# Attention block on eight cores: weights laid out by the host, later loads moved back, the later rotations by VectorE

## The chip, the cores and the metric

The kernel runs on the 8 cores of one Trainium2 chip, one launch, each core on one sequence of the batch; the cores do not talk to each other. A core has TensorE (PE, with its weight loads PEld), VectorE (DVE), ScalarE (ACT), GpSimd (POOL) and SyncE (SP), which here issues every DMA. Times are device microseconds of the slowest core.

## The reference

Input x is 8 x 1024 x 512, float32; each core has one 1024 x 512 slice. What is computed:

```python
xn = layernorm(x)
q = (xn @ wq) as 32 heads of 16;  k, v = (xn @ wk), (xn @ wv) as 8 heads of 16
q, k = rope(q), rope(k)       # pairs (even, odd): e*cos - o*sin, e*sin + o*cos
scores = q @ k.T / 4, causal; probs = softmax(scores)    # 4 query heads share one k, v head
s = (probs @ v) @ wo
g = silu(xn @ (weight * scale_weight[:, None]).T + bias)
out = x + s * g
```

All of it is float32. The rotations use tables of cos and sin over the 1024 positions.

## The kernel before, in words

**Tiles.** The 1024 rows are 8 tiles (T 0 to 7) of 128, in two halves. Each tile is normalised (LN: statistics, NORM: the subtraction and scaling; GpSimd computes rstd in between), turned by TensorE (`("T", t)`) and copied to `xn_T`. Projections are jobs of four chunks `("C", job, c)` that accumulate in one PSUM bank: `("E", half, i)` and `("O", half, i)` give the even and odd components of 16 query heads each, `("K", half)` the keys, `("V", half)` the values, `("F", t)` the gate of one tile, `("W", t)`, `("WP", t)`, `("WF", t)` the output projection.

**Rotation, splitting, stacking.** The scores are computed in bfloat16 from three parts of each operand. A projected tile m (0 and 3: keys of the two halves; 1, 2, 4, 5: queries) is rotated, its high part is copied by ScalarE (`("PART", m, 0)`, line 1110), the rest is subtracted (`("SPLIT", m, 0)`, line 550), once more for part 1, and the three parts are stored in HBM (`("STORE", m)`, line 579). They are loaded again, stacked, as `k_stack` (`KFIRST`, `KLOAD`, line 592) and, for step s, `q_stack` (`("QLOAD", s)`, line 612). `KEDGE` and `QEDGE` load the rows that carry the causal mask. Tiles 0 and 1 are rotated by VectorE straight from the projection's bank (`rope_banks`, lines 531 to 543); tiles 2 to 5 are first copied out by ScalarE (`EVAC`, lines 1095 and 1098) and rotated by GpSimd in three pieces (`rope_step`, lines 503 to 515).

**Steps and slots.** There are 16 steps (8 key heads, two query halves), each with four query heads. A step has two passes. `("A", s, i)` computes row-wise scores, of which VectorE takes the maxima (line 899); GpSimd splits these in three (`("S", s)`, lines 1181 to 1187), TensorE turns them (`("M", s)`, line 809), VectorE copies them to `m_rows` (line 912), and SP copies them into `q_stack` with three small DMAs (`("MLOAD", s)`, line 619). Then the second pass runs: a slot z is one step and one tile of 128 keys, with four blocks of scores (`("ST", z, h)`, line 837), which need MLOAD of their step, four exponentials (line 1157), a mask by GpSimd where the tile lies on the diagonal (line 1242), and `("PV", z)` two slots later (line 867). 96 slots in all; step 0 has slots 0 to 3, step 1 slots 4 to 7.

**What sets the order.** All is written out ahead. `PROLOGUE` is TensorE's order before slot 0. `FILL` spreads the later projections over the slots: K 1 ends in slot 3, E 1 0 in 6, O 1 0 in 8, E 1 1 in 11, O 1 1 in 14, V 1 in 18, F 4 to 7 by 31. `A_SLOTS` spreads the maxima pass at an even rate of columns. `ACT_SIDE`, `DVE_SIDE`, `POOL_SIDE` and `SP_SIDE` hold what the other engines do in each slot beside their regular work; each engine works its list in order, and waits on semaphores. On VectorE `run` does the slot's reductions and puts one side operation after each. `place_banks` gives each piece one of four PSUM banks by estimated costs.

**The prologue before.** SP loads x 0 to 3, the first half of wq (as stored, into the `probs` buffer), wv, wk, x 4 to 7, the two rotation tables, the second half of wq, scale_weight and the gate's weight (line 663, into `probs`). ScalarE rearranges wq and wk into `w_qk`, five copies (lines 1063 and 1070), and scales the gate's weight (`SCALE`, line 1114); TensorE turns that (`("WT", t)`, line 822) and VectorE copies it to `w_f` (line 920). After the first stores and loads SP issues, still ahead of slot 0's own list, the second halves of the two tables (lines 674 and 677) and wo in eight DMAs (line 681). The last gate of the first half, `("G", 3)`, stands on GpSimd in slot 1, ahead of `("S", 1)`.

Of the kernel before, what the change touches and what calls it, by code (L numbers as in the profile page):

```python
# [216 lines left out]
SA_AT = {o: n for n, o in enumerate(o for o in ORDER if o[0] in ("T", "WT", "A", "M") and o not in ACT_T)}  # L217
# [3 lines left out]
TURNED_JOBS = [("E", 0, 0), ("O", 0, 0), ("K", 0)]  # L221
# [54 lines left out]
IN_PARTS = (0, 1)  # L276
for m in (3, 4, 5):
    for job in TILE_JOBS[m]:
        ACT_SIDE[JOB_END[job] + 1].append(("EVAC", job))
# [43 lines left out]
def build(nc, x, wq, wk, wv, wo, wf, wscale, wbias, rope_q, rope_k, edge_q, edge_k, out):  # L323
    with ExitStack() as ctx:
# [237 lines left out]
        def _(sp):  # L562
            def side(name):
# [746 lines left out]
```

## Time and profile before

| | |
|---|---|
| median of 3 runs | 352.37 us (350.96 to 352.67) |
| the profiled execution, its own time | 350.77 us |
| its slowest core's span (core 2) | 348.6 us |
| spans of the 8 cores | 340.0 to 348.6 us |
| busy share PE, DVE, ACT, POOL | 92%, 71%, 59%, 38% |
| TensorE's mean granted clock | 0.975 to 0.990 of full speed |
| read from HBM, written | 16.90 MB, 6.03 MB |
| largest loads | weight of the gate 1024 KB; wo 8 x 128 KB; a half of wq, or of the query table, 512 KB; wk, wv, bias and a half of the key table 256 KB each |

A busy share is an average over stages with different limits. Matmuls are pipelined, so a busy PE is not PE at its peak. A time of an execution is some microseconds more than its slowest core's span.

### The profile page before, as it was taken

What the parts mean: (1) busy time and instruction counts of PE and PEld (TensorE: products, weight loads), DVE (VectorE), ACT (ScalarE), POOL (GpSimd) and SP (SyncE); (2) the same over time, 40 slices, a digit from 0 to 9 for tenths busy, and PEclk for the clock granted to TensorE, in tenths of its full rate; (3) what the DMA queues carried; (4) which work ended last, traced back from release to release, by engine and by line L of the source; (5) the groups of instructions that cost most, each with busy time, mean ns of one, the idle gap of its engine ahead of it and who ended that gap; (6) DMA issues with size and microseconds to landing.
All of it is one profiled execution on the core that took longest, in us unless ns stands there. A gap on an engine that the chain in (4) does not pass through costs nothing.

```text
span 347.3 us, 13494 instructions; the slowest of 8 cores (340.0 to 348.6 us)
## 1 busy us (share of the span) xinstructions
PE 320.2 (92%) x5894; PEld 180.7 (52%) x5894; DVE 248.1 (71%) x452; ACT 205.3 (59%) x446; POOL 132.5 (38%) x205
## 2 busy tenths in 40 slices
PE   6799879973899899999999999999999999999993
PEld 5644634642467567555454555556545554544440
DVE  4557564752477877799899886887999999940126
ACT  2426112630457565757579576476787879698950
POOL 4110835550377898931321222321322121213342
PEclk9999998988899999999999999999999999999999
DMA  7952685599002503421030020120000000000003
GB/s 191 295 170 76 137 156 147 154 225 129 4 15 59 122 4 126 114 97 48 3 96 3 5 80 2 38 77 3 32 6 2 6 2 5 3 3 2 2 2 121
DMA packets 16783, 23.98 MB, mean 69 GB/s; under 512 B 3902, under 2 KB 10934, under 8 KB 16630
## 3 DMA queue, kind: packets, MB, share of 16 engines
q1 hardware_dynamic: 16726, 23.14, 26.0%
q8 instruction: 46, 0.75, 0.9%
q14 instruction: 11, 0.09, 0.1%
HBM read 16.90 MB, written 6.03 MB: 66 GB/s over the span
## 4 chain that ended last, share of the span: by engine, by line
PE 65%; POOL 8%; issue 7%; ACT 6%; DVE 5%; DMA 5%; SPq 3%; DVEq 0%; POOLq 0%; ACTq 0%
PE pp L694 21%; PE st L694 15%; PE o_ps L867 14%; PE pp L793 6%; ACT probs L1157 5%; PE pp L699 3%; DMA w_v<-L_attn_wv 2%; DVE mp L899 2%; DMA bias_bc<-L_ffn_bias 2%; PE pp L739 2%; POOL probs L1242 2%; POOL ev L509 1%; PE pp L798 1%; SPq L579 1%; PE pp L816 1%
## 5 line engine op out<-in xcount | busy, mean ns | idle before, releaser
L1157 ACT ACTIVATE probs<-st 128x512 f32<-128x512 f32 (+3 forms) x384 | 168.4, 495 | 85.1 <-PE st L694 83.1
L899 DVE TENSOR_REDUCE mp<-pp 128x1 f32<-128x512 f32 (+3 forms) x297 | 181.3, 652 | 43.7 <-PE pp L798 33.1
L694 PE MATMUL st<-q_stack,k_stack 99*32 99x512 bf16 (+3 forms) x1536 | 133.9, 328 | 7.7 <-DMA q_stack<-m_rows 5.3
L1242 POOL TENSOR_SCALAR_AFFINE_SELECT probs<-probs 128x512 f32<-128x512 f32 x64 | 40.7, 636 | 112.1 <-ACT probs L1157 112.1
L694 PEld LDWEIGHTS st<-q_stack,k_stack 99*32 99x32 bf16 x1536 | 55.1, 97 | 49.4 <-ACT probs L1157 27.6
L867 PE MATMUL o_ps<-probs,v_ones 128*32 128x512 f32 (+3 forms) x704 | 74.4, 483 | 0.0
L793 PE MATMUL pp<-k_stack,q_stack 96*32 96x352 bf16 (+11 forms) x916 | 67.8, 279 | 0.8 <-ACT v_ones L1085 0.4
L694 PE MATMUL pp<-k_stack,q_stack 96*32 96x512 bf16 x512 | 52.4, 381 | 0.4
L798 PE MATMUL pp<-k_stack,q_stack 128*32 128x128 bf16 (+1 forms) x976 | 51.8, 202 | 0.0
L793 PEld LDWEIGHTS pp<-k_stack,q_stack 96*32 96x32 bf16 x916 | 33.6, 97 | 26.3 <-issue 12.3
L798 PEld LDWEIGHTS pp<-k_stack,q_stack 128*32 128x32 bf16 x976 | 33.4, 98 | 18.2 <-issue 14.0
L694 PE MATMUL pp<-w_f,xn_T 128*32 128x512 f32 x224 | 32.7, 609 | 1.9 <-issue 1.6
L694 PE MATMUL pp<-w_o,a_T 128*32 128x512 f32 x256 | 33.3, 593 | 0.2 <-DVE gate L1002 0.2
L867 PEld LDWEIGHTS o_ps<-probs,v_ones 128*32 128x32 f32 x704 | 24.2, 110 | 5.0
L694 PEld LDWEIGHTS pp<-k_stack,q_stack 96*32 96x32 bf16 x512 | 16.6, 95 | 17.6 <-DVE mp L899 7.5
L472 POOL TENSOR_TENSOR a_pair<-xn,r_sum 128x256 f32<-128x256 f32 x15 | 9.3, 622 | 25.2 <-DVE r_sum L963 25.2
L694 PE MATMUL pp<-xn_T,w_qk 128*32 128x512 f32 x128 | 18.8, 621 | 0.0
L1110 ACT CAST parts<-ev 128x1024 bf16<-128x1024 f32 (+1 forms) x12 | 10.7, 900 | 10.3 <-DVE ev L542 7.4
L1124 ACT ACTIVATE gate<-y_f 128x512 f32<-128x512 f32 x8 | 5.0, 629 | 18.7 <-DVE y_f L985 18.7
L699 PE MATMUL pp<-xn_T,w_qk 128*128 128x512 f32 x32 | 15.0, 625 | 0.0
L956 DVE STREAM_TRANSPOSE xn<-o_sb 128x512 f32<-128x512 f32 (+1 forms) x17 | 11.4, 671 | 4.8 <-ACT o_sb L1132 4.7
L1002 DVE SCALAR_TENSOR_TENSOR y_f<-pp,gate 128x512 f32<-128x512 f32 x3 | 2.1, 692 | 17.6 <-PE pp L694 17.6
(96 smaller groups left out, 291.4 us busy)
## 6 DMA issues: line engine op xcount, KB each, us to landing
q_stack<-q_parts SPq DMA_DIRECT2D x16, 192.0 KB, 3.4
q_parts<-parts SPq DMA_DIRECT2D x3, 768.0 KB, 4.9
x_t<-x SPq DMA_DIRECT2D x8, 256.0 KB, 6.7
q_stack<-q_parts SPq DMA_DIRECT2D x16, 128.0 KB, 3.1
out<-x_t SPq DMA_DIRECT2D x8, 256.0 KB, 2.1
probs<-L_attn_wq SPq DMA_DIRECT2D x2, 512.0 KB, 8.6
cos_sin<-rope_q SPq DMA_DIRECT2D x2, 512.0 KB, 6.6
probs<-L_ffn_weight SPq DMA_DIRECT2D x1, 1024.0 KB, 12.8
```

What stands on the lines that cost most here:

```text
L472: queue.tensor_tensor(blocks(a_pair[:, pair % 2, :], cols)[:, :, side * HD:(side + 1) * HD], blocks(o_t[:, n % 2, :], cols)[:, :, 0:HD], r ...
L694: mm = nc.tensor.matmul(to[j:j + 32, :], stationary[:, j:j + 32], moving, start=start, stop=stop)
L699: return nc.tensor.matmul(to, stationary, moving, start=start, stop=stop)
L739: mm = nc.tensor.matmul(pp[half * KROWS + j:half * KROWS + j + STRIP, bank, e * KCOLS:(e + 1) * KCOLS], w_qk[:, i, 4, e * KROWS + j:e * KR ...
L793: nc.tensor.matmul(to[j:j + STRIP, 0:own], q_stack[0:DATA_ROWS, n % QBUF, one], k_stack[0:DATA_ROWS, first // HALF, g, 0:own], start=True, ...
L798: mm = nc.tensor.matmul(to[j:j + STRIP, own:width], q_stack[:, n % QBUF, one], k_stack[:, first // HALF, g, None, own:own + STRIP].to_broa ...
L867: mm = nc.tensor.matmul(o_ps[32 * h:32 * h + 32, first:first + n], v_ones[:, kt, s % KV, :], probs[:, z % PBUF, h, 0:n], start=(kt == 0), ...
L899: nc.vector.tensor_reduce(mp[:, n % 2, h:h + heads, column], got[:, 0:heads * width].rearrange("p (h k) -> p h k", h=heads), AX.X, ALU.max ...
L956: nc.vector.transpose(o_t[:, n % 2, cols], o_sb[:, n % 2, cols]).then_inc(o_turned, 1)
L1110: nc.scalar.copy(parts[:, n % 2, part, :, cols], ev[:, n % 2, :, cols]).then_inc(part_copied[n], 1)
L1157: nc.scalar.activation(probs[:, z % PBUF, h, 0:n], st[:, unit % ST_BANKS, 0:n], ACT.Exp).then_inc(exp_done, 1)
L1242: nc.gpsimd.affine_select(out=probs[:, z % PBUF, :, 0:P], in_=probs[:, z % PBUF, :, 0:P], pattern=[[0, R], [1, P]], compare_op=ALU.is_ge, ...
```

## The change

The host permutes wq and wk to the order in which `w_qk` holds them, one contiguous 256 KB block for each of its five tiles; wo to the order of `w_o`'s partitions; and transposes the gate's weight. SP loads all of these directly. scale_weight is broadcast over the partitions (256 KB), and VectorE multiplies `w_f` by it. The weight transposes (`WT`), their copies, `place_weights` and ScalarE's `SCALE` are gone. The order of loads, of TensorE's prologue and of VectorE's first operations changes; T 3 is copied by ScalarE in place of VectorE; M 0 comes two F chunks later.

The second halves of the tables and wo go back: the key table behind STORE 2, the query table with QEDGE 5 and QLOAD 5 to slot 3, wo in four DMAs of 256 KB to slots 11, 14, 17 and 20. `("G", 3)` goes from slot 1 to slot 2.

Tiles 3, 4 and 5 are rotated by VectorE from the banks (`TURN`, with `rope_banks`): tile 3 in slot 4, tile 4's halves in slots 7 and 9, tile 5's in slots 12 and 15. Their parts, splits and stores come two slots earlier.

```diff
-DVE_T = (2, 3)
-W_ORDER = (0, 1, 4, 2, 3)
+DVE_T = (2,)
-A0_CHUNKS, M0_AT = 6, 8
+A0_CHUNKS, M0_AT = 6, 10
-PROLOGUE = ([("T", 0), ("T", 1), ("T", 2), _v[0], ("T", 3), _v[1]]
-            + projection([("E", 0, 0), ("O", 0, 0), ("K", 0), ("E", 0, 1), ("O", 0, 1)]) + _v[2:]
-            + [("WT", t) for t in range(HT)] + projection([("F", 0)])
+PROLOGUE = ([("T", t) for t in range(HT)] + _v[:1]
+            + projection([("E", 0, 0), ("O", 0, 0), ("K", 0), ("E", 0, 1), ("O", 0, 1)]) + _v[1:]
+            + projection([("F", 0)])
...
-TURNED_JOBS = [("E", 0, 0), ("O", 0, 0), ("K", 0)]
+TURNED_JOBS = [("E", 0, 0), ("O", 0, 0), ("K", 0), ("K", 1)] + [(e, 1, i) for e in "EO" for i in range(2)]
...
+TURNS = (1, 0, 3, 4, 5)
 for m in (3, 4, 5):
     for job in TILE_JOBS[m]:
-        ACT_SIDE[JOB_END[job] + 1].append(("EVAC", job))
+        DVE_SIDE[JOB_END[job] + 1] += [("TURN", m, odd) for odd in ((0, 1) if m == 3 else ("EO".index(job[0]),))]
     r = JOB_END[TILE_JOBS[m][-1]] + 1
-    POOL_SIDE[r] += [("ROPE", m, 0)]
-    POOL_SIDE[r + 1] += [("ROPE", m, 1)]
-    POOL_SIDE[r + 2] += [("ROPE", m, 2)]
...
+    for part in range(2):
+        ACT_SIDE[r + 1 + part].append(("PART", m, part))
+        POOL_SIDE[r + 1 + part] += [("SPLIT", m, part)]
+    STORE_SLOT[m] = r + 4
+    SP_SIDE[r + 4] += [("STORE", m)] + ([("KLOAD", 1)] if m == 3 else [])
...
-POOL_SIDE[1].append(("G", HT - 1))
+POOL_SIDE[2].append(("G", HT - 1))
...
+SP_SIDE[3] += [("TABLE", 0), ("QEDGE", QBUF - 1), ("QLOAD", QBUF - 1)]
+for c in range(NC):
+    SP_SIDE[Q_DONE + 2 + 3 * c].append(("WO", c))
...
         def rope_banks(eng, m, odd):
...
+            cols, b, hf, i = tile_columns(m), m % 2, m // 3, m % 3
+            table, job = (cos_sin, ("EO"[odd], hf, i - 1)) if i else (cos_sin_k, ("K", hf))
...
+                eng.wait_ge(table_loaded[0 if i else 1], 16 * (hf + 1))
+                if m != TURNS[0]:
+                    last = TURNS[TURNS.index(m) - 1]
+                    eng.wait_ge(roped[last], roped_count(last))
+                if hf:
+                    eng.wait_ge(split[m - 2], 2)
...
+                elif kind == "TABLE":
+                    for m in ((1, 2) if n == 0 else (0,)):
+                        sp.wait_ge(roped[m], roped_count(m))
+                    table, rows = (cos_sin_k, rope_k) if n else (cos_sin, rope_q)
+                    sp.dma_start(table[:, :, :], rows[1]).then_inc(table_loaded[n], 16)
+                elif kind == "WO":
+                    sp.dma_start(w_o[:, n, :], wo[n]).then_inc(wo_loaded, 16)
...
+            load_tile(0)
             sp.dma_start(w_v[:, :, :], wv.rearrange("(p c) n -> p c n", c=NC)).then_inc(wv_loaded, 16)
-            sp.dma_start(raw_k, wk.rearrange("(p c) n -> p c n", c=NC)).then_inc(wk_loaded, 16)
-            for t in range(HT, NT):
-                load_x(t)
+            load_tile(1)
+            load_x(HT)
+            load_x(HT + 1)
             sp.dma_start(cos_sin[:, :, :], rope_q[0]).then_inc(table_loaded[0], 16)
+            load_tile(4)
             sp.dma_start(cos_sin_k[:, :, :], rope_k[0]).then_inc(table_loaded[1], 16)
...
+            load_x(HT + 2)
+            load_x(HT + 3)
+            load_tile(2)
+            load_tile(3)
+            sp.dma_start(w_f[:, :, :], wf.rearrange("(p c) n -> p c n", c=NC)).then_inc(wf_loaded, 16)
+            sp.dma_start(scale_bc[:, :], wscale.rearrange("(a n) -> a n", a=1).to_broadcast([P, D])).then_inc(
+                wf_loaded, 16)
...
+            for name in ([("KEDGE", 0), ("QEDGE", 0), ("STORE", 1, 0), ("STORE", 0, 0), ("STORE", 0, 1), ("STORE", 1, 1),
+                          ("STORE", 0, 2), ("STORE", 1, 2), ("KFIRST", 0, (2,)), ("KFIRST", 0, (1,)), ("QLOAD", 0, (0, 1)),
+                          ("KFIRST", 0, (0,)), ("QLOAD", 0, (2,)), ("BIAS", 0), ("KEDGE", 1), ("QEDGE", 1), ("KLOAD", 0)]
                          + [("QLOAD", s) for s in range(1, 4)]
-                         + [("MLOAD", 0), ("QEDGE", 2), ("QEDGE", 3), ("STORE", 2), ("QEDGE", 4), ("QEDGE", 5),
-                            ("QLOAD", 4), ("QLOAD", 5)]):
+                         + [("MLOAD", 0), ("QEDGE", 2), ("QEDGE", 3), ("STORE", 2), ("TABLE", 1), ("QEDGE", 4),
+                            ("QLOAD", 4)]):
                 side(name)
...
+                elif kind == "SCALE":
+                    if n == 0:
+                        dve.wait_ge(wf_loaded, 32)
+                    nc.vector.tensor_tensor(w_f[:, n, :], w_f[:, n, :], scale_bc[:, :], ALU.mult).then_inc(wf_scaled, 1)
...
+            for name in [("LN", 0), ("LN", 1), ("NORM", 0), ("LN", 2), ("NORM", 1), ("LN", 3), ("NORM", 2), ("NORM", 3)]:
+                side(name)
+            run([("T", 2)], [("LN", HT), ("LN", HT + 1)])
+            rope_banks(dve, 1, 0)
...
-                run(SLOTS[z], sorted(first + DVE_SIDE[z], key=lambda n: n[0] not in ("Y", "W", "WP")))
+                run(SLOTS[z], sorted(first + DVE_SIDE[z], key=lambda n: n[0] not in ("Y", "W", "WP", "TURN")))
...
+def laid_out(w):
...
+    q_tiles = wq.reshape(P, NC, 2, 2 * KV, KV, 2).transpose(2, 5, 0, 1, 4, 3).reshape(4, P, NC, P)
+    k_tile = wk.reshape(P, NC, KV, KV, 2).transpose(0, 1, 4, 3, 2).reshape(1, P, NC, P)
+    wo_rows = wo.reshape(NC, 2, R, HD, D).transpose(0, 2, 1, 3, 4).reshape(NC, P, D)
+    laid = {"wqk": np.concatenate([q_tiles, k_tile]), "wv": wv, "wo": wo_rows, "wf": wf.T, "scale": scale, "bias": bias}
```

## Rows read from the trace of the kernel before

**Rows 1.** Spans and mean granted TensorE clock of three cores.
```profile
...
core 2: 348.6 us, clock 0.980
...
core 5: 340.0 us, clock 0.985
...
core 7: 346.0 us, clock 0.990
```

**Rows 2.** Stretches, cores 2, 5, 7: length, PE, PEld, DVE, ACT, POOL busy, clock.
```profile
70.36:94.28 23.92, 15.12 (x286) 8.73 (x282) 7.26 (x13) 5.46 (x14) 5.82 (x11) 0.79 0.66 114
...
70.35:85.63 15.28, 11.43 (x286) 7.75 (x282) 7.26 (x13) 5.35 (x15) 5.83 (x11) 1.00 0.69 142
...
72.27:91.41 19.14, 13.00 (x286) 7.97 (x282) 7.27 (x13) 5.46 (x15) 5.83 (x11) 0.91 0.60 113
```

**Rows 3.** Waits, core 2, 77 to 90 us: total, times, longest us.
```profile
PE st L694 <- DMA q_stack<-m_rows: 6.4, 1, 6.4
```

**Rows 4.** Timeline of SP's DMA issues, core 2: start, us, what.
```profile
70.58 0.42 SPq L674 DMA_DIRECT2D cos_sin_k<-rope_k  x1
...
72.62 3.99 SPq L681 DMA_DIRECT2D w_o<-L_attn_wo  x8
76.65 1.79 SPq L619 DMA_DIRECT2D q_stack<-m_rows  x3
```

**Rows 5.** Chain of waits, core 2, before slot 3: start, us, what.
```profile
72.55 1.26 POOL gate L1206
73.81 0.15 POOL m_parts L1181
```

**Rows 6.** Chain of waits (first row) and timeline (the rest), core 2, prologue.
```profile
3.40 8.35 DMA w_v<-L_attn_wv
...
10.85 0.55 DVE L940 TENSOR_SCALAR xn<-x_t,mean_var,rstd 128x512 f32<-128x512 f32 x1 [0.66 <-POOL rstd L1170]
...
11.88 2.05 PE L699 MATMUL pp<-w_v,xn_T 128*128 128x128 f32 x8 [0.79 <-DMA w_v<-L_attn_wv]
...
13.72 1.06 PE L816 MATMUL pp<-ident,xn 128*128 128x128 f32 x4
...
16.29 4.01 PE L699 MATMUL pp<-xn_T,w_qk 128*128 128x512 f32 x8
...
37.43 1.23 PE L822 MATMUL pp<-ident,probs 128*128 128x128 f32 x8 [0.30 <-DVE w_f L920]
...
38.49 3.60 PE L699 MATMUL pp<-w_f,xn_T 128*128 128x512 f32 x8
```

**Rows 7.** Timeline, core 2: the bias, its issue and who waits for it.
```profile
40.29 0.58 SPq L629 DMA_DIRECT2D bias_bc<-L_ffn_bias  x1
...
46.47 0.69 DVE L985 TENSOR_TENSOR y_f<-pp,bias_bc 128x512 f32<-128x512 f32 x1 [2.79 <-DMA bias_bc<-L_ffn_bias]
```

**Rows 8.** Groups by line and shape, GpSimd, core 2: busy us, mean ns, idle before.
```profile
L509 POOL TENSOR_TENSOR ev<-ev,cos_sin 128x1024 f32<-128x1024 f32 x3 | 7.1, 2367 | 0.1
```

**Rows 9.** Timeline, core 2: rotations by VectorE from the banks.
```profile
20.41 0.69 DVE L531 TENSOR_TENSOR ev<-pp,cos_sin 128x512 f32<-128x512 f32 x1 [0.87 <-PE pp L699]
...
23.77 0.69 DVE L535 TENSOR_TENSOR turn<-pp,cos_sin 128x512 f32<-128x512 f32 x1 [2.08 <-PE pp L699]
...
25.89 0.69 DVE L542 TENSOR_TENSOR ev<-turn 128x512 f32<-128x512 f32 x1
...
27.49 0.42 DVE L531 TENSOR_TENSOR ev<-pp,cos_sin_k 128x256 f32<-128x256 f32 x1 [0.91 <-PE pp L739]
...
29.47 0.43 DVE L542 TENSOR_TENSOR ev<-turn 128x256 f32<-128x256 f32 x1
```

**Rows 10.** Stretches of core 5: slots 4-15, 16-20 and 21-35; columns as in Rows 2.
```profile
81.80:122.67 40.87, 38.48 (x963) 25.75 (x954) 29.89 (x55) 25.84 (x61) 30.13 (x46) 1.00 0.21 48
122.67:139.38 16.71, 15.50 (x432) 11.29 (x423) 11.83 (x22) 11.53 (x25) 15.52 (x18) 1.00 0.43 116
139.38:182.06 42.68, 41.81 (x848) 21.02 (x839) 40.73 (x75) 28.60 (x69) 12.33 (x26) 1.00 0.20 54
```

More of the change, by code:

```diff
@@ L213 @@
 ORDER = PROLOGUE + [o for ops in SLOTS for o in ops] + TAIL
-SA_AT = {o: n for n, o in enumerate(o for o in ORDER if o[0] in ("T", "WT", "A", "M") and o not in ACT_T)}
+SA_AT = {o: n for n, o in enumerate(o for o in ORDER if o[0] in ("T", "A", "M") and o not in ACT_T)}
 TURNED = {o: n for n, o in enumerate(ACT_T)}
@@ L348, in build @@
         w_f = sb("w_f", [P, NC, D])
-        scale_c = sb("scale_c", [P, NC])
+        scale_bc = sb("scale_bc", [P, D])
         bias_bc = sb("bias_bc", [P, D])
@@ L661, in _ @@
-            with nc.allow_non_contiguous_dma(reason="512 scales, once"):
-                sp.dma_start(scale_c[:, :], wscale.rearrange("(c p) -> p c", p=P)).then_inc(wf_loaded, 16)
-            sp.dma_start(raw_f, wf.rearrange("(c p) n -> p c n", p=P)).then_inc(wf_loaded, 16)
-            for name in ([("KEDGE", 0), ("QEDGE", 0), ("STORE", 1, 0), ("STORE", 0, 0), ("STORE", 1, 1), ("KFIRST", 0, (2,)),
-                          ("QLOAD", 0, (0,)), ("STORE", 0, 1), ("STORE", 1, 2), ("STORE", 0, 2), ("KFIRST", 0, (1,)),
-                          ("QLOAD", 0, (1, 2)), ("KFIRST", 0, (0,)), ("BIAS", 0), ("KEDGE", 1), ("QEDGE", 1), ("KLOAD", 0)]
+            load_x(HT + 2)
@@ L745, in chunk @@
                     if start:
-                        pe.wait_ge(w_placed, W_ORDER.index(tile) + 1)
-                    mm = times(pp[:, bank, :], w_qk[:, c, tile, :], xn_T[:, c, :], start, stop)
+                        pe.wait_ge(w_qk_loaded[tile], 16)
+                    mm = times(pp[:, bank, :], w_qk[:, tile, c, :], xn_T[:, c, :], start, stop)
                 else:
@@ L1013, in run @@
                     side(name)
-            for t in range(0, HT, 2):
-                side(("LN", t))
-                side(("LN", t + 1, 0))
-                side(("NORM", t))
-                side(("LN", t + 1, 1))
-                side(("NORM", t + 1))
-            run([("T", 2), ("T", 3)], [])
-            for t in range(HT, NT):
-                side(("LN", t))
-            for m in (1, 0):
-                for odd in range(2):
-                    rope_banks(dve, m, odd)
-            for name in [("SPLIT", 1, 0), ("SPLIT", 0, 0), ("SPLIT", 1, 1), ("SPLIT", 0, 1)]:
+            for name in [("LN", 0), ("LN", 1), ("NORM", 0), ("LN", 2), ("NORM", 1), ("LN", 3), ("NORM", 2), ("NORM", 3)]:
+                side(name)
+            run([("T", 2)], [("LN", HT), ("LN", HT + 1)])
+            rope_banks(dve, 1, 0)
+            for t in range(HT + 2, NT):
+                side(("LN", t))
+            rope_banks(dve, 1, 1)
+            for odd in range(2):
+                rope_banks(dve, 0, odd)
+            for name in ([("SPLIT", 1, 0), ("SPLIT", 0, 0), ("SPLIT", 0, 1), ("SPLIT", 1, 1)]
+                         + [("SCALE", c) for c in range(NC)]):
                 side(name)
-            run([("WT", t) for t in range(HT)], [])
             for name in [("NORM", 4), ("NORM", 5)]:
@@ L1298 @@
     args = [nc.dram_tensor("x", (S, D), F32, kind="ExternalInput").ap()]
-    shared = {name: np.ascontiguousarray(inputs[name]) for name in _WEIGHTS}
+    shared = laid_out({name: np.asarray(inputs[name]) for name in _WEIGHTS})
     shared["rope_q"] = rope_table(P // (HD // 2)) * np.float32(HD ** -0.5)
```

101 lines of the change are left out of this document (23 added, 78 removed).

## The prediction

> **What bounds the kernel now.** I read the cores' spans first [rows 1]: 340.0 us on the quickest core, 348.6 on the slowest, at nearly one mean clock, so something differs between cores by 8 us that the program does not. The profiled execution took 350.77 us, 2.2 us more than its slowest core's span; the median of the three runs shown is 352.37, 1.6 us above the profiled one.
>
> A view by stretches finds the difference [rows 2]. The main loop has 96 slots of four score blocks and four exponentials; I cut where a slot's first exponential starts. Slots 2 to 4 take 15.28 us on core 5, 23.92 on core 2, 19.14 on core 7. On core 5 TensorE is busy 11.43 us of them at clock 1.00, the work in these slots without stalls. On core 2 it is 15.12 us busy because the granted clock is 0.79 (a mix of the 2.4 and 1.2 GHz levels), after an idle stretch.
>
> The waits name the stall [rows 3]: 6.4 us of TensorE for q_stack<-m_rows, the row maxima that step 1's first scores need. SP's list of issues says why it is late [rows 4]: the three small maxima DMAs are issued from 76.65 us, right behind the key table (70.58), the query table and eight w_o loads (72.62 to 76.6), 256 + 512 + 1024 KB, and land only when the scores start, near 88 us. So the stall is a backlog of loads that nobody needs yet.
>
> Just before it the chain of waits passes through GpSimd [rows 5]: the last gate operation at 72.55 us for 1.26 and its partner ahead of it, and only then, at 73.81, the split of the maxima. In the prologue the chain starts with w_v, 8.35 us from issue to landing [rows 6]; TensorE waits for it in front of tile 3's transposes, and the first query projection begins at 16.29 us. Later SP issues stores and loads one behind another, the bias only at 40.29 us; VectorE awaits its landing until 46.47 before it reduces further maxima [rows 7].
>
> **The change, part by part.**
>
> *Start.* The weights come in order, 256 KB per tile, so ScalarE's five rearranging copies go; w_v stands behind 1.25 MB instead of 1.5 MB, and V's first chunk stands behind T3. Tile 3 is normalised at 10.85 us now [rows 6]; the new order of LN and NORM fills VectorE's waits for rstd (the row's 0.66 us, twice), which brings that to about 9.7 us. It ends at 10.2 (0.55 long); then T3 for its 1.06 us, V chunk 0 for its 2.05, and the query projection starts near 13.4 us in place of 16.29: -2.9. V chunk 1 moves behind, which is counted below.
>
> *Behind it.* Four weight transposes (rows' 1.23 us per two, plus the waits between) go, 2.5 us in all, V chunk 1 (1.0 us at the full clock) comes in: -1.5 net, so the first F projection would end 4.4 us earlier than at 38.49 + 3.60 = 42.1, at 37.7 [rows 6]. It needs w_f scaled: VectorE does four 512-column multiplications in place of four copies of the same length, after the splits, by about 33.7 us, before F starts at 34.1. If that cover fails, it costs what VectorE is late, at most the 2.7 us of the four.
>
> *SP's chain.* Rotation and splits follow the projections, -2.9. ScalarE has no scaling between the parts, and SP issues all stores before it waits for a landing: I take 1.3 us more, two issues of 0.6 us that now fall into the wait. So bias and all loads behind it go out 4.2 us earlier. TensorE's 4.4 and SP's 4.2 agree: I take -4.0 for the start of slot 0. Bounds: -2.0, if the same DMA backlog (the same bytes plus 256 KB for scale_bc) sets the landing of step 1's queries, and -5.5, if also the two F chunks put ahead of M 0 fill an idle stretch.
>
> *Slots 2 to 4.* The last gate goes to slot 2, behind step 1's maxima: its two operations, 1.26 us each, leave the chain in front of 73.81, -2.5 us [rows 5]. What is late next is the last reduction of the maxima, which ends about a gate operation's time earlier. In front of MLOAD 1 SP now has QLOAD 4 and one 256 KB table issued near 59 us; the query table, QEDGE 5 and QLOAD 5 come behind it in slot 3, w_o in four loads in slots 11 to 20, hidden by 17 slots until W. The wait goes, and with it the lower clock: 15.28 - 11.43 = 3.9 us on core 5, 12.5 on core 2, 7.7 on core 7, the 2.5 us included. Lower bound of the gain: 2.5 us on each; no gain above the TensorE time of 11.43 is possible.
>
> *Keys' and queries' later rotations.* Off GpSimd come three steps per tile, the longest 2.37 us [rows 8], and five ScalarE copies. VectorE gets, by the prologue's rows [rows 9], 20.41 to 21.7 for an even half (1.3), 23.77 to 26.58 for an odd one (2.8), 27.49 to 29.90 for the keys (2.4): 2.4 + 2 x 4.1 = 10.6 us, all within slots 4 to 15. There, on core 5, VectorE is busy 29.89 of 40.87 us [rows 10]: 40.5 with the addition, the whole stretch. Where it is busiest, in slots 21 to 35, it reaches 40.73 of 42.68 us, 95%. 40.5 / 0.95 = 42.6: +1.8 us. Slots 16 to 20 take 16.71 us with GpSimd 15.52 busy; without the last tile's rotation five slots cost five times the 42.68 / 15 = 2.85 of the next stretch, 14.2: -2.5. Sum -0.7; I take -0.5, since the odd half's four operations are not interleaved with reductions, and TensorE has two banks for maxima meanwhile. Bounds: -5.3 (VectorE's 29.89 + 11.83 + 10.6 = 52.3 is all that is left of 57.6 us) and +10.6 (each added microsecond on the path, no relief from GpSimd). The new waits on VectorE (table landed, projection made, earlier tile done) have maxima reductions queued behind them, and TensorE waits for those; projection and table are ready a slot or more before.
>
> One cost stands in no row: the two combining operations per tile read two SBUF operands, and in the prologue GpSimd was idle beside them. The Trainium skill, page "SBUF — State Buffer", section "Who interferes with whom", says that a VectorE instruction with two SBUF inputs and a GpSimd one that reads SBUF exclude each other for their whole length. No run yet shows it here; it would speak against this part. As a mechanism of this kernel, six combinings may each stand behind a running GpSimd split; by the bounds, nothing or the 2.37 us of the longest neighbour each, 0 to 14 us. I take the low end: GpSimd is busy 30.13 of 40.87 us in slots 4 to 15 [rows 10], and some 19 once 11 us of rotations are gone, so half the time nothing runs beside them.
>
> *Sum.* Core 2: 348.6 - 4.0 - 12.5 - 0.5 = 331.6. Core 5: 340.0 - 4.0 - 3.9 - 0.5 = 331.6. Core 7: 346.0 - 4.0 - 7.7 - 0.5 = 333.8, the slowest of the three, since its slot 0 starts late and stays so. With 2.2 us around the span: 336.0 against the profiled 350.77. The median of the runs lay 1.6 higher; I forecast between the two, 337.0 us.
>
> **Rivals.**
> 1. The wait moves. MLOAD 2, needed at slot 8, has the query table, QEDGE 5, QLOAD 5 and QLOAD 6 before it, 1.4 MB issued from slot 3. The old backlog of 1.8 MB cost 10.0 us on core 2 (12.5 less 2.5). For it: as many bytes on one queue. Against it: five slots, some 17 us, lie between. Or MLOAD 1 is late for another reason than the loads. Either gives back 6 to 8 us: 344.
> 2. VectorE is the bound and TensorE follows it, by half to all of the 10.6 us: 342 to 348, taken as 345. For it: 99% of the stretch would be asked of VectorE, where 95% is the most it shows over many slots. Against it: what is late in slot 15 can be made up in slots 16 to 20, where VectorE is busy 11.83 of 16.71 us.
> 3. The combinings wait for GpSimd, by the mechanism told above: six times 1.2 us, half the bound, 344.
> 4. Slower. A rotation at the head of VectorE's queue holds the reductions so long that TensorE idles and its clock falls, as at the maxima wait: 10.0 us for a wait row of 6.4. There are five such visits in slots 4 to 15. From two of them on (20 us) the 15 us gained are gone; three give 337 + 30 = 367. Against it: the longest visit is 2.8 us, below half the 6.4, and a projection is complete before its visit.
> 5. More gain: the start at -5.5 and the rotations at -3: 333.
>
> **How the numbers follow.** Forecast 337 (332 to 341) has 0.58, rival 5 0.12, rival 1 0.10, rival 2 0.10, rival 3 0.05, rival 4 0.03, and 0.02 is left for no change. The range from 329 to 346 leaves out rival 4, no change and the far part of 2. A measurement of this kernel tells 0.5% (1.8 us) from no change. All cases but two are faster by more than that: faster 0.95, same 0.02, slower 0.03.
>
> **What would show it.** Right: the first query projection at 13 to 14 us; slot 0 four us earlier on each core; no TensorE wait for q_stack<-m_rows above 1 us and clock 1.00 in slots 2 to 4, 11 to 12 us long; all cores within 6 us of each other; slots 4 to 15 some 42 us with VectorE about 95% busy, slots 16 to 20 near 14. Wrong: a maxima wait at slot 8 (rival 1); slots 4 to 15 above 46 us (rival 2); combinings longer than 0.69 us or started late beside a GpSimd split (rival 3); a clock below 1.00 behind a rotation (rival 4). The forecast falls as a whole if slots 2 to 4 still take over 15 us on the slowest core.

## The result: 340.1 us, 0.968 of the kernel before

The changed kernel takes 340.12 us (median of 10 runs, 339.7 to 341.05), the kernel before 351.85 us in the same series: a ratio of 0.9678, 95% interval 0.9655 to 0.970. The forecast was 337.0 us, range 329 to 346. The profiled execution of the changed kernel took 340.61 us.

In some executions part of the chip runs at a lower granted clock whatever the kernel; comparisons leave those executions and cores out, so of the first four experiments I read cores 4 to 7 alone (there the kernel before had a mean span of 345.8 us, the changed kernel in its own series 336.3, 0.972), and of two later ones the cores that are named.

Spans of the changed kernel, to be read against [rows 1]:

```profile
...
core 2: 337.1 us, clock 0.979
...
core 4: 338.5 us, clock 0.984
...
core 7: 334.9 us, clock 0.990
```

The cores now lie within 3.6 us of each other (8.6 before). Where the time went, cut as in the prediction at the first exponential of a slot; mean and extremes over the eight cores of either trace, in us. Slot 4 stands in two rows, as in the prediction: before, it takes 5.6 us on the mean, at the lower clock that the late maxima leave behind, and 3.8 on core 5, so 1.8 of the 42.7 us are no work of slots 4 to 15. The forecast's first two entries are worked out from the mean before, the others are the prediction's:

| stretch | before | after | forecast |
|---|---|---|---|
| start of slot 0 | 62.5 (60.1 to 65.7) | 58.1 (57.4 to 59.0) | 58.5 (-4.0) |
| slots 0 and 1 | 6.6 | 6.9 | 6.6 (no term) |
| slots 2 to 4 | 21.8 (15.3 to 25.5) | 11.3 (11.0 to 11.5) | 11.43 |
| slots 4 to 15 | 42.7 (40.9 to 43.6) | 47.5 (46.2 to 49.0) | 42.6 |
| slots 16 to 20 | 17.0 | 16.1 (15.2 to 16.9) | 14.2 |
| slots 21 to 35 | 42.7 | 42.7 | |
| slots 36 to 95 and the end | 158.0 | 157.7 | |

The view by stretches of the changed kernel, core 2: slots 2 to 4, 4 to 15, slot 9 alone, 16 to 20, 21 to 35; columns as in [rows 2]:

```profile
65.32:76.73 11.41, 11.21 (x286) 7.33 (x282) 8.62 (x18) 4.88 (x13) 5.85 (x10) 1.00 0.41 83
72.91:121.62 48.71, 41.06 (x960) 26.53 (x952) 39.42 (x73) 23.82 (x56) 19.18 (x35) 0.93 0.42 100
90.57:98.20 7.63, 5.00 (x95) 2.66 (x86) 5.27 (x10) 2.36 (x6) 1.08 (x2) 0.78 0.77 160
121.62:136.84 15.22, 15.15 (x434) 11.54 (x430) 11.56 (x22) 11.23 (x25) 9.00 (x16) 0.99 0.44 105
136.84:179.52 42.68, 41.81 (x848) 21.52 (x839) 40.72 (x75) 28.60 (x69) 11.57 (x23) 1.00 0.17 46
```

Slots 2 to 4 are as forecast: 11.2 of 11.4 us busy, clock 1.00. The second row is the surprise. VectorE has 39.42 us of work in 48.71, far from full, GpSimd's is down to 19.18 us (30.13 in [rows 10]), and yet the stretch is longer than before, at clock 0.93. The third row finds the place: slot 9 alone takes 7.63 us at clock 0.78. Before, on the same core, it was

```profile
108.23:111.50 3.27, 3.27 (x90) 2.55 (x85) 2.45 (x6) 2.76 (x8) 1.78 (x3) 1.00 0.03 5
```

TensorE's waits in it, then VectorE's timeline there (start, us, engine, line, operation, idle time before):

```profile
PE pp L794 <- DVE mp L894: 2.6, 1, 2.6
```

```profile
90.35 1.29 DVE L894 TENSOR_REDUCE mp<-pp 128x1 f32<-128x512 f32 x2 [0.19 <-PE pp L799]
91.56 0.68 DVE L532 TENSOR_TENSOR turn<-pp,cos_sin 128x512 f32<-128x512 f32 x1
92.15 0.68 DVE L533 TENSOR_TENSOR ev<-pp,cos_sin 128x512 f32<-128x512 f32 x1
92.94 0.69 DVE L536 TENSOR_TENSOR ev<-ev 128x512 f32<-128x512 f32 x1
93.67 0.69 DVE L539 TENSOR_TENSOR ev<-turn 128x512 f32<-128x512 f32 x1
94.27 0.68 DVE L894 TENSOR_REDUCE mp<-pp 128x2 f32<-128x512 f32 x1
```

The odd half's four operations stand in a row from 91.56 to 94.27 us. The reduction behind them frees the bank that TensorE's next maxima need, so TensorE waits 2.6 us. Slot 15 shows the same with a wait of 3.1 us (7.3 us long, 3.1 before). Core 3 has slot 9 with the same wait of 2.6 us, but the clock stays up:

```profile
91.04:97.25 6.21, 3.58 (x93) 2.26 (x84) 5.16 (x10) 2.36 (x5) 1.09 (x2) 1.00 0.89 173
```

TensorE is busy 3.58 us there and 5.00 us on core 2, for the same matmuls. So a visit costs by its wait first (6.21 us instead of 3.26), and by the clock on top of it. In slots 9 and 10 the clock falls on four of the eight cores: together they take 9.2 us without the fall and 10.6 to 10.9 with it. Behind slot 15, with the wait of 3.1 us, it falls on all eight, and part of the fall stands in slot 16 (4.1 us at clock 0.89 on core 4).

### The profile page after: what moved, and what is told of

It reads as the page before. It is cut to its first block, busy times and chain, and to the rows that moved or that the text cites. A ratio compares the mean times of both kernels' runs of the same rounds, so it can differ in the third digit from the quotient of the medians.

```text
span 338.5 us, 13447 instructions; the slowest of 8 cores (334.9 to 338.5 us)
## 1 busy us (share of the span) xinstructions
PE 314.7 (93%) x5878; PEld 177.9 (53%) x5878; DVE 260.1 (77%) x469; ACT 195.9 (58%) x433; POOL 115.9 (34%) x190
## 4 chain that ended last, share of the span: by engine, by line
PE 74%; DVE 11%; ACT 5%; issue 4%; DMA 3%; SPq 2%; DVEq 0%; ACTq 0%
PE pp L695 26%; PE st L695 17%; PE o_ps L862 16%; PE pp L794 7%; DVE mp L894 4%; ACT probs L1124 4%; PE pp L700 3%; PE pp L799 1%; PE pp L740 1%; DMA q_stack<-q_parts 1%; SPq L576 1%; DMA x_t<-x 1%; PE pp L817 1%; DVE gate L998 1%; PE pp L857 1%
## 5 line engine op out<-in xcount | busy, mean ns | idle before, releaser
L1209 POOL TENSOR_SCALAR_AFFINE_SELECT probs<-probs 128x512 f32<-128x512 f32 x64 | 40.9, 639 | 127.6 <-ACT probs L1124 127.4
L695 PEld LDWEIGHTS st<-q_stack,k_stack 99*32 99x32 bf16 x1536 | 55.9, 97 | 41.7 <-ACT probs L1124 25.9
L794 PE MATMUL pp<-k_stack,q_stack 96*32 96x352 bf16 (+9 forms) x916 | 66.2, 277 | 7.3 <-DVE mp L894 7.1
L799 PEld LDWEIGHTS pp<-k_stack,q_stack 128*32 128x32 bf16 x976 | 32.6, 98 | 18.8 <-issue 14.5
L695 PE MATMUL pp<-w_f,xn_T 128*32 128x512 f32 x224 | 31.6, 617 | 1.3 <-issue 1.3
L1087 ACT CAST parts<-ev 128x1024 bf16<-128x1024 f32 (+1 forms) x12 | 10.7, 898 | 15.2 <-DVE ev L539 13.4
L952 DVE STREAM_TRANSPOSE xn<-o_sb 128x512 f32<-128x512 f32 (+1 forms) x17 | 11.4, 670 | 4.8 <-ACT o_sb L1104 4.7
## 6 DMA issues: line engine op xcount, KB each, us to landing
w_qk<-wqk SPq DMA_DIRECT2D x5, 256.0 KB, 10.9
w_f<-wf SPq DMA_DIRECT2D x1, 1024.0 KB, 11.5
```

The costliest lines, as they stand in the source:

```text
L695: mm = nc.tensor.matmul(to[j:j + 32, :], stationary[:, j:j + 32], moving, start=start, stop=stop)
L794: nc.tensor.matmul(to[j:j + STRIP, 0:own], q_stack[0:DATA_ROWS, n % QBUF, one], k_stack[0:DATA_ROWS, first // HALF, g, 0:own], start=True, ...
L799: mm = nc.tensor.matmul(to[j:j + STRIP, own:width], q_stack[:, n % QBUF, one], k_stack[:, first // HALF, g, None, own:own + STRIP].to_broa ...
L952: nc.vector.transpose(o_t[:, n % 2, cols], o_sb[:, n % 2, cols]).then_inc(o_turned, 1)
L1087: nc.scalar.copy(parts[:, n % 2, part, :, cols], ev[:, n % 2, :, cols]).then_inc(part_copied[n], 1)
L1209: nc.gpsimd.affine_select(out=probs[:, z % PBUF, :, 0:P], in_=probs[:, z % PBUF, :, 0:P], pattern=[[0, R], [1, P]], compare_op=ALU.is_ge, ...
```

## The experiments

Two theories of the 5 us. *Blocked queue*: the order of VectorE's operations is at fault, four in a row. *Load* (rival 2 of the prediction): VectorE's added work costs its time wherever it stands. The first four kernels part them, and price the loads' move. In all diffs TURN is one visit of VectorE's rotation; a fourth entry says which of its operations are meant.

**One operation to a gap, spread over three slots.**

```
-        DVE_SIDE[JOB_END[job] + 1] += [("TURN", m, odd) for odd in ...]
+        DVE_SIDE[JOB_END[job] + 1] += [("TURN", m, odd, k) for odd in ... for k in range(2)]
+    DVE_SIDE[r + 1].append(("TURN", m, 1, 2))      # subtract
+    DVE_SIDE[r + 2].append(("TURN", m, 1, 3))      # add
```

> The changed kernel with VectorE's rotations of tiles 3 to 5 cut up: each product goes into a gap of its own between two reductions, the subtraction follows one slot later, the addition two slots later, the parts three and four slots later (the store at r + 6, as in the kernel before). The same operations and the same VectorE busy time, in another order. Theory (the queue is blocked: the odd half's four operations stand in a row at the head of VectorE's queue, PE waits 2.6 and 3.1 us for the reduction behind them and its clock falls): slots 9 and 15 come back from 6.3 and 7.1 us to about 3.5, slots 4 to 15 take 42 to 43.5 us instead of 46.2 to 49.0, the ratio to the kernel before is 0.953 to 0.958 (about 336 us). Rival (VectorE's load is the bound: the added 8.5 us of work between slots 4 and 16 cost their time wherever they stand): slots 4 to 15 stay at 45.5 us or more, the ratio at 0.965 to 0.970.

Slots 9 and 15 take 3.95 and 3.98 us, slots 4 to 15 41.69 us on each of the four cores, mean span 331.1 us over six runs (0.957 of 345.8). The same operations, the same VectorE work, 5.6 us less than the 47.3 that these cores take in the changed kernel: as the cause of the 5 us, the load theory falls. One cost shows elsewhere. Parts, splits and store stand two slots later here, and core 7 waits in slot 19 for its queries: slots 16 to 20 take 19.6 us there, 15.8 to 16.7 on the other three:

```profile
PE pp L703 <- DMA q_stack<-q_parts: 2.5, 1, 2.5
```

**One operation to a gap, all in one slot.** As above with r and r in place of r + 1 and r + 2; parts and store stay where the change put them.

> The changed kernel with the odd half's four operations still in one slot, but one to a gap, behind one reduction each; parts and store as in the changed kernel. Theory (blocked queue): a single operation of 0.7 us in a gap holds a reduction up by no more than the PE's spare; slots 9 and 15 take about 4 us each, slots 4 to 15 43 to 44.5 us, the ratio 0.956 to 0.961. Rival (load of the slot: 5.3 us of VectorE work in a slot of some 3.2 us cannot fit, in whatever order): slots 9 and 15 stay at 5 us or more each, slots 4 to 15 at 45 us or more, the ratio at 0.964 or above.

Mean span 329.8 us over nine runs (0.954 of 345.8). VectorE's timeline in slot 9, and in the second block core 4's slots 4 to 15, slot 9 and slots 16 to 20 (columns as in [rows 2]):

```profile
92.94 0.68 DVE L537 TENSOR_TENSOR turn<-pp,cos_sin 128x512 f32<-128x512 f32 x1
93.53 0.68 DVE L902 TENSOR_REDUCE mp<-pp 128x2 f32<-128x512 f32 x1
94.13 0.68 DVE L539 TENSOR_TENSOR ev<-pp,cos_sin 128x512 f32<-128x512 f32 x1
94.73 0.27 DVE L915 CAST m_rows<-pp 48x128 bf16<-48x128 f32 x1
94.93 0.68 DVE L543 TENSOR_TENSOR ev<-ev 128x512 f32<-128x512 f32 x1
```

```profile
74.08:115.56 41.48, 38.43 (x963) 24.98 (x954) 37.24 (x71) 23.89 (x56) 19.08 (x35) 1.00 0.46 110
91.95:96.05 4.10, 3.59 (x95) 2.25 (x86) 4.10 (x9) 2.37 (x6) 1.10 (x2) 1.00 0.86 184
115.56:130.58 15.02, 14.95 (x433) 11.41 (x424) 12.52 (x24) 11.16 (x25) 9.26 (x17) 1.00 0.48 137
```

Reductions and rotation alternate, VectorE is busy all of slot 9's 4.10 us, and the clock is 1.00. So the load is not free either: with the order mended, slot 9 is as long as VectorE's work in it, 0.8 us more than before. Slots 4 to 15 beat the expectation (41.5 instead of 43 to 44.5), and with the early store slots 16 to 20 take 15.0 us on every core.

**Rotation by GpSimd again.** TURNED_JOBS, the EVAC, ROPE, PART, SPLIT and STORE entries of tiles 3 to 5 as in the kernel before; all else changed.

> The changed kernel with tiles 3 to 5 copied out of their banks by ScalarE and rotated by GpSimd again, as in the kernel before; start, loads and gate stay changed. It says what that part of the change is worth by itself. Theory: slots 4 to 15 go back to the 40.9 to 43.6 us of the kernel before, slots 16 to 20 to 16.7 to 17.8, together 2.5 to 4 us less than in the changed kernel: ratio 0.956 to 0.961. If the rotation by VectorE brings a net gain (GpSimd's stall in slot 12, 5.9 us, gone): ratio 0.970 or above.

Slots 4 to 15 take 41.3 us (41.0 to 41.7, slot 4 at the full clock), slots 16 to 20 16.9 us, mean span 331.7 us (0.959). As the change was written, its rotation part *lost* some 5 us (63.6 against 58.2 us for slots 4 to 20); one to a gap it gains 1.7 (56.5 us). The gain lies in slots 16 to 20 (15.0 us instead of 16.9; slot 18 takes 2.4 instead of 5.1). In slots 4 to 15 the two are level, 41.5 and 41.3 us: slot 12 takes 3.0 us instead of 5.9, but slots 9, 11, 14 and 15 are 0.6 to 0.8 us longer each. GpSimd's timeline in slot 12, then ScalarE's:

```profile
100.77 1.28 POOL L510 TENSOR_TENSOR ev<-ev 128x512 f32<-128x512 f32 x1
102.12 1.28 POOL L513 TENSOR_TENSOR ev<-turn 128x512 f32<-128x512 f32 x1
```

```profile
103.44 1.04 ACT L1091 CAST parts<-ev 128x1024 bf16<-128x1024 f32 x1 [1.82 <-POOL ev L513]
104.39 1.24 ACT L1128 ACTIVATE probs<-st 128x384 f32<-128x384 f32 x3
```

It is a blocked queue too, one engine further on: ScalarE's copy of the high part waits 1.8 us for the last rotation step, the next exponentials stand behind that copy, and TensorE waits 1.2 us for them.

**Loads before slot 0 again.**

```
-  ("STORE", 2), ("TABLE", 1), ("QEDGE", 4), ("QLOAD", 4)
+  ("STORE", 2), ("QEDGE", 4), ("QEDGE", 5), ("QLOAD", 4), ("QLOAD", 5), ("TABLE", 1), ("TABLE", 0), ("WO", 0..3)
-SP_SIDE[3] += [("TABLE", 0), ("QEDGE", QBUF - 1), ("QLOAD", QBUF - 1)]   (and the WO loop)
```

> The changed kernel with the second tables, the output weights, QEDGE 5 and QLOAD 5 issued before slot 0 again, as in the kernel before (the output weights still in four transfers). Theory (SP stands in these issues and waits, MLOAD 1 and so m_rows comes late; slots 2 to 4 took 15.3 to 25.5 us): slots 2 to 4 go from 11.0 to 11.5 us to 15 to 22 us, the ratio to 0.985 to 1.0. Rival (what held slots 2 to 4 was the late gate G 3 or the lower start, not SP): slots 2 to 4 stay under 13 us, the ratio at or below 0.975.

Slots 2 to 4 take 20.6 us (18.3 to 22.2), mean span 345.3 us (0.999 of 345.8), 9.0 us more than with the move. Without the loads' move the changed kernel gains nothing. TensorE's wait and SP's issues, core 4:

```profile
PE st L693 <- DMA q_stack<-m_rows: 8.2, 1, 8.2
```

```profile
67.65 0.36 SPq L627 DMA_DIRECT2D cos_sin<-rope_q  x1
68.05 2.37 SPq L629 DMA_DIRECT2D w_o<-wo  x4
70.47 3.01 SPq L613 DMA_DIRECT2D q_stack<-m_rows  x3
```

It is the picture of [rows 3, 4], in four w_o loads instead of eight. In the changed kernel (core 2) the maxima go out with the key table, QEDGE 4 and QLOAD 4 ahead (256, 128 and 384 KB), the last of them issued by 64.3 us:

```profile
68.45 2.77 SPq L616 DMA_DIRECT2D q_stack<-m_rows  x3
71.32 0.53 SPq L630 DMA_DIRECT2D cos_sin<-rope_q  x1
```

**The loads' move alone, on the kernel before.** The same places in SP's list, w_o as eight transfers.

> The kernel before with nothing changed but the late loads: the second tables, QEDGE 5 and QLOAD 5 and the output weights leave the list ahead of slot 0 and go to the places that the changed kernel gives them (the output weights still as eight transfers, two to a place). Theory: slots 2 to 4 fall from 15.3 to 25.5 us to 11.4 plus the 2.5 us that the forecast gave to gate G 3 in slot 1, so 13.5 to 14.2 us on every core; slot 0 starts where it did (60 to 66 us); slots 4 to 20 as in the kernel before. A ratio of 0.975 to 0.985. Rival (the late loads pay only with the shorter start, since the transfers of the start themselves hold m_rows): slots 2 to 4 above 15 us, ratio 0.99 or more.

The profiled execution took 346.33 us; there is no ratio, and the trace is what is read. Slot 0 starts at 63.2 us on the mean (62.5 before), so the move doesn't touch the start. Slots 2 to 4 take 14.8 us instead of 21.8: -7.0 on the mean. That is a little over the expected 13.5 to 14.2: two cores show 13.6 to 13.8, six 15.1 to 15.3. What is left above 11.4 has a name, PE pp L813 <- POOL m_parts L1191, 2.4 us on core 0, the gate's. The mean span falls by less than 7.0 us, from 345.6 to 340.5: slot 0 starts 0.8 us later, and slots 5 to 15 and 16 to 20 give back 0.8 and 0.4 us. And the cores still lie 8.7 us apart (335.8 to 344.5), with slot 0 starting between 59.8 and 66.1 us: the late maxima were not the only difference between cores.

**Gate G 3 in slot 1.** On the one-to-a-gap version, `POOL_SIDE[2]` back to `POOL_SIDE[1]`.

> The one-by-one version (b_same_slot) with gate G 3 back in slot 1 on GpSimd, ahead of slot 2's masks. The forecast gave this 2.5 us: slots 2 to 4 take 13.5 to 14.2 us instead of 11.4 to 11.8, the ratio 0.963 to 0.966. Rival (in the kernel before, GpSimd waited in slot 3 for nothing but m_rows; the gate is hidden): slots 2 to 4 at 11.4 to 12 us.

Slots 2 to 4 take 14.4 us (13.6 to 15.2), ratio 0.9614 (0.9555 to 0.9672). The chain of waits of core 0 ahead of slot 3's scores:

```profile
65.28 1.25 POOL gate L1178
66.53 0.07 issue
66.60 1.26 POOL gate L1181
67.86 0.15 POOL m_parts L1156
...
69.01 0.23 PE pp L818 x2
```

Four cores show 13.6 us and four 15.2: about the forecast's 2.5 us, and on half of the cores 1.6 us more. That is the clock again. Slot 2 on core 0 and on core 1, where TensorE waits the same 2.4 us:

```profile
64.41:70.60 6.19, 3.77 (x98) 2.36 (x94) 2.20 (x5) 1.49 (x5) 4.55 (x8) 1.00 0.22 65
```

```profile
65.91:73.35 7.44, 5.01 (x92) 3.11 (x88) 2.24 (x5) 1.49 (x5) 4.54 (x8) 0.81 0.19 55
```

The version it was made from takes 11.6 us (four cores), so the gate is worth 2.8 us on the mean. The loads' 7.0 and the gate's 2.8 us make up most of the 10.5 us of slots 2 to 4.

**Two and two.** Both products in one gap, subtraction and addition in the next.

> The changed kernel with the odd half's four operations in two pairs: the two products in one gap, the subtraction and the addition in the next, all in the same slot. Between four in a row (slots 9 and 15: 6.3 and 6.9 us) and one by one (4.1 and 4.0 us). Theory: PE stands still once VectorE's block is longer than what PE has in hand; a pair holds a reduction up by 1.4 us instead of 2.7, which PE has in hand, so slots 9 and 15 take 4.0 to 4.6 us and slots 4 to 15 41.5 to 43 us. Rival (each operation over one in a row costs its time): slots 9 and 15 take 5 us or more each.

Ratio 0.952 (0.9482 to 0.9558), 334.0 to 334.7 us. Slots 9 and 15 take 4.69 and 4.58 us, one at the upper edge of the expectation and one a little over it, and 0.6 us above one to a gap. So a pair is not quite free: TensorE has less in hand than 1.4 us. It waits 1.6 us at most, and the clock stays at 1.00 on all eight cores. Slots 5 to 7 on the other hand take 10.5 us instead of 11.2, since tile 3's six short operations don't spill into slot 5.

**Three and one.**

> The changed kernel with the odd half's two products and the subtraction in a row and the addition in the next gap of the same slot: the step between two and two (longest wait of PE 1.6 us, granted clock 1.00, slots 9 and 15 at 4.7 and 4.6 us) and four in a row (waits 2.6 and 3.1 us, clock 0.78, 6.6 and 6.9 us on the mean). If only the block's length counts, each operation more in the row costs its 0.69 us: the longest wait is 2.0 to 2.3 us and slots 9 and 15 take 5.2 to 5.4 us. If the clock falls here too, they take 5.8 us or more and the granted clock of these slots is under 0.9.

On five cores slot 9 takes 5.49 us, on cores 2, 5 and 6 6.0 to 6.9. Slot 9 on core 1 and, under it, on core 5, where TensorE's wait for the reduction is 1.9 us on both:

```profile
90.19:95.69 5.50, 3.59 (x96) 2.26 (x86) 4.99 (x10) 2.37 (x6) 1.09 (x2) 1.00 0.87 177
```

```profile
91.83:98.68 6.85, 4.95 (x91) 2.69 (x81) 5.08 (x10) 2.37 (x6) 1.09 (x2) 0.78 0.84 158
```

Both answers are right in part. Where the clock holds, each operation more in the row costs 0.6 to 0.8 us: slot 9 goes 4.09, 4.69, 5.49, 6.22 us for 1, 2, 3, 4 in a row. Where it falls, slots 9 and 10 together take 10.1 us instead of 8.5, so 1.6 us come on top; it falls there on three cores and behind slot 15, with a wait of 2.4 us, on six. The ratio, 0.9583 (0.949 to 0.9676), lies between those of two and of four in a row.

**M 0 after 8 chunks.**

> The one-by-one version (b_same_slot) with the first maxima's transpose M 0 back after 8 of the 12 gate chunks, where it was in the kernel before, instead of after 10. If the chunks ahead of M 0 fill PE's wait for VectorE, slot 0 starts 0.5 to 1.5 us later than with 10 (57.5 to 61 us there). If it makes no difference, the start (57 to 61 us) and the ratio (0.957) stay.

Ratio 0.9552 (0.9514 to 0.959). Slot 0 starts at 59.5 us on the mean, at 59.3 on the four cores read of the version it was made from; slots 0 and 1 take 6.57 us instead of 6.8 to 7.1. The two chunks moved ahead of M 0 bring nothing that these runs tell.

**The bias early.**

> The one-by-one version with the gate's bias issued right behind the last store of the queries' parts, ahead of the first keys' and queries' loads. The forecast had the first gate sum wait for the bias in the changed kernel's start (bias issued at 38.4 us, the wait 1.95 us of VectorE). If that wait is on the path, slot 0 starts 1 to 2 us earlier (57.5 to 61 us there). Rival: the bias's 256 KB hold back the transfers of q_stack, for which the first units wait, and slot 0 starts 0 to 1.5 us later.

Its times give no ratio. In the trace, on cores 2 to 5, slot 0 starts at 61.8, 57.7, 58.9 and 59.6 us: no gain over the 58.0 to 61.1 us of the version it was made from. The bias alone is not what slot 0 waits for; whether its move costs a little stays open.

**The mixture, and one to a gap again.** Tile 3 in pairs, tiles 4 and 5 one to a gap:

```
+        DVE_SIDE[JOB_END[job] + 1] += ([("TURN", m, 0, 0, 1), ("TURN", m, 1, 0, 1), ("TURN", m, 1, 2, 3)] if m == 3 else
+                                       [("TURN", m, "EO".index(job[0]), k) for k in range(2)])
```

> A version to beat both: tile 3's rotation in pairs within slot 4 (as in l_two_two, where slots 5 to 7 took 10.1 to 10.7 us instead of 11.2), tiles 4 and 5 one operation to a gap (as in b_same_slot, where slots 9 and 15 took 4.1 and 4.0 us instead of 4.7 and 4.6). If the slots' times add up: slots 4 to 15 take 40.4 to 41.2 us, slots 16 to 20 15.0, the time is about 333.5 us and the ratio 0.948 to 0.952. If the order of tile 3 shifts the later slots too, slots 4 to 15 stay at 41.5 or more and the ratio at 0.952 to 0.956.

> The one-by-one version once more (the same kernel as b_same_slot), on the same chip as m_mixed: slots 4 to 15 at 41.5 us, a ratio of 0.952 to 0.957 against 0.968 for the changed kernel.

The mixture takes 332.6 us (331.9 to 332.9), a ratio of 0.9435 (0.938 to 0.949): faster than the kernel before and the changed one, and a little more so than the 0.948 to 0.952 expected. Core 2, slots 4 to 15 and 16 to 20:

```profile
75.15:115.47 40.32, 38.27 (x962) 25.31 (x953) 37.23 (x71) 23.66 (x56) 19.51 (x35) 1.00 0.47 114
...
115.47:130.48 15.01, 14.95 (x433) 11.45 (x424) 12.52 (x24) 11.17 (x24) 9.28 (x17) 1.00 0.50 144
```

The slots' times add up: over the eight cores slots 4 to 15 take 40.5 us on the mean (40.3 to 41.2), the 41.5 us of one to a gap less the 1.0 that slots 5 to 7 lose (10.2 instead of 11.2). The repetition gives no ratio; its cores 4 and 5 repeat 41.5 us for slots 4 to 15 and 15.0 for 16 to 20, with spans of 328.9 and 328.3 us.

## Why the forecast came out 3 us low

*The number.* By the prediction's own terms the mean over the eight cores comes to 345.6 - 4.0 - 10.4 - 0.5 = 330.7 us; measured are 336.4, 5.7 us more. The forecast itself was only 3.1 us low, since two other things made up for part of it. It put the slowest core, core 7, 3.1 us above that mean (333.8 us, "since its slot 0 starts late and stays so"); measured are 2.1 us, and core 7 starts slot 0 first (57.4 us) and is the quickest, 334.9. And it put the median 1.0 us above the profiled execution; measured, it is 0.5 us below. That part is luck.

*What bounded the kernel.* Right about the stall: the loads ahead of the maxima were its cause, and early loads alone bring back 20.6 us in slots 2 to 4. That the late maxima were the difference between cores is half of it: with the loads moved alone the cores stay 8.7 us apart, for the most part by their starts.

*Slots 2 to 4.* Right: 11.3 us on the mean (11.0 to 11.5), against 11.43. The gate's share of 2.5 us was measured at 2.8.

*Start.* The sum is right on the mean, -4.3 us against -4.0, but not core by core (-1.9 to -8.3), and its making differs. Rows of the changed kernel, core 2, to be read against [rows 6, 7]:

```profile
13.78 6.44 PE L700 MATMUL pp<-xn_T,w_qk 128*128 128x512 f32 x12
...
35.10 3.60 PE L700 MATMUL pp<-w_f,xn_T 128*128 128x512 f32 x8
41.53 0.22 PE L794 MATMUL st<-k_stack,q_stack 96*32 96x32 bf16 x3 [2.83 <-DMA q_stack<-q_parts]
```

```profile
38.42 0.42 SPq L634 DMA_DIRECT2D bias_bc<-bias  x1
...
44.68 0.69 DVE L981 TENSOR_TENSOR y_f<-pp,bias_bc 128x512 f32<-128x512 f32 x1 [1.95 <-DMA bias_bc<-bias]
```

The first query projection begins at 13.78 us, forecast 13.4. TensorE's first F projection ends at 38.70, not 37.7, and then waits for the queries until 41.53, one microsecond earlier than in the kernel before. SP issues the bias 1.9 us earlier, not 4.2. So the two terms that were to agree, TensorE's 4.4 and SP's 4.2, came to 3.4 and 1.9: both were too large, and that their sum held is partly luck. The rest of the 4.3 us lies between the first maxima and slot 0, where the cores' spread of 5.6 us went down to 1.6. That small spread is one execution's: the later versions with the same start show 2.6 to 4.2 us over eight cores, and their means, some over four cores, lie between 57.6 and 59.3 us. The trace doesn't say whether shorter waits for queries and bias did it or the queries' loads for later steps, and moving M 0 or the bias alone changed nothing that could be measured. The cause stays open.

*Keys' and queries' rotations: the step that failed.* The term for slots 4 to 15 was +1.8 us from VectorE's load on core 5's 40.87, where slot 4 runs at the full clock. Measured are 47.5 us: +6.7 against that row, and +4.8 against the mean of 42.7 only because that mean holds the 1.8 us of slot 4. Both halves of the term were off.

The load costs less than forecast: one to a gap, slots 4 to 15 take 41.5 us, +0.6 against core 5's row, with VectorE 37.24 us busy instead of 40.5. It is not free: the longer slots 9, 11, 14 and 15 pay for it, and the shorter slot 12 gives nearly all of that back. Where operations follow each other at once they are 0.68 us long and 0.60 apart, which 29.89 + 10.6 had left out.

The order costs 6.0 us (47.5 - 41.5): slots 9 and 15 account for 5.4 of them. The prediction named the cause in half a sentence ("not interleaved with reductions, and TensorE has two banks for maxima meanwhile") and gave it 0.2 us (-0.5 in place of -0.7); rival 4 then priced it at 10 us a visit, from a wait of 6.4 us, and set the longest visit's 2.8 us against it as too short to matter. It was not: each operation in a row costs 0.6 to 0.8 us from the second one on, and a fall of the clock 1.4 to 1.7 us on top, seen with three and four in a row and not with two. Two visits, both odd halves of 512 columns, cost 2.5 and 2.9 us on the mean. Rival 4's mechanism was true; its size and its chance were not.

*Slots 16 to 20.* 16.1 us instead of 14.2. One to a gap gives 15.0. Of the 1.1 us between, 0.8 stand in slot 16, where the clock is still down behind slot 15's wait on all eight cores (0.70 to 0.97); the remaining 0.8 us over 14.2 is a term that was too large.

*Rivals.* 1: no, TensorE's waits in slots 4 to 15 are for reductions (6.9 us in three), none for maxima loads. 2: its listed sign, over 46 us, came, but by the first two experiments not its cause; a sign read off a sum can't tell two causes apart; the row of what stood in front of the late reduction does. 3: the changed kernel's slots don't test it. Its four combinings of 512 columns take 692 and 693 ns (core 2), and nothing of GpSimd's ran beside them. One to a gap does (core 4, slot 15):

```profile
114.66 0.68 DVE L543 TENSOR_TENSOR ev<-ev 128x512 f32<-128x512 f32 x1
```

```profile
114.81 1.02 POOL L1217 TENSOR_SCALAR_AFFINE_SELECT probs<-probs 128x512 f32<-128x512 f32 x1 [2.77 <-ACT probs L1132]
```

The combining keeps its 0.68 us; the mask that starts behind it takes 1.02 instead of 0.63. So the two do get in each other's way, but here VectorE was not the one held up. In the prologue four scalings that read two SBUF operands run beside GpSimd's rotation:

```profile
32.61 4.63 DVE L937 TENSOR_TENSOR w_f<-w_f,scale_bc 128x512 f32<-128x512 f32 x4
37.16 3.96 DVE L932 TENSOR_SCALAR xn<-x_t,mean_var,rstd 128x512 f32<-128x512 f32 x2
```

```profile
33.39 1.64 POOL L497 TENSOR_TENSOR turn<-ev,cos_sin 128x512 f32<-128x512 f32 x1 [10.86 <-ACT ev L1075]
34.98 1.72 POOL L499 TENSOR_TENSOR turn<-ev,cos_sin 128x512 f32<-128x512 f32 x1
```

The four take 4.63 us instead of four times 0.69 (the shortest 0.68, the longest 1.76), GpSimd's steps 1.64 and 1.72 instead of 1.27. The Trainium skill, page "SBUF — State Buffer", section "Who interferes with whom", has these two kinds exclude each other. The trace agrees nearly in full: counted at 0.60 us from one start to the next, 1.7 us of scaling and 2.5 of rotation stand in the 3.85 us from 33.39 on. TensorE's F projection beside them takes 3.60 us, as before, so it cost TensorE nothing.

## What to carry to other kernels

When work moves into the queue of an engine that another one waits for, ask how long the longest row of it is, not only how much it is: one operation to a gap cost some 0.8 us in its slot here, and four in a row 2.5 to 3 us more at the same load. A sum over a stretch hides such a row, so cut the trace to single slots and look at what stands in front of the late operation. Loads that nobody needs yet belong behind the small transfer that somebody does. What such a move is worth depends on the rest: 5 us of mean span on the kernel before, 9 in the changed kernel, whose other parts without it gain nothing together.

## What the runs showed of the hardware

- TensorE's granted clock fell after waits of 1.9 us on three of eight cores, of 2.4 us on six of eight (and on four of eight in slot 2), of 2.6 us on four and of 3.1 us on all eight; the others stayed at 1.00 with the same wait (slot 9: 5.50 and 6.85 us; 6.21 and 7.63 us). Behind waits of 1.1 and 1.6 us (two and two) it stayed at 1.00 on all eight. I had tied it to a wait of 6.4 us. A fall cost 1.4 to 1.7 us, counted over the slot and the next one.
- VectorE's normalising operation, with one operand in SBUF besides its two scalars, is stretched beside GpSimd's rotation too: 1.98 us on the mean of two against 0.55 alone [rows 6].
- A combining by VectorE kept its 0.68 us beside a mask that GpSimd started behind it, and the mask took 1.02 us instead of 0.63 (one to a gap, slot 15, core 4).
